# Infini-attention and sine/cosine FFN block: the second half of the FFN's matmuls moved behind the first half-tile's output, and the running memory summed in SBUF

## The chip, the cores and the metric

The kernel runs on the 8 cores of one Trainium2 chip. Each core takes one of the 8 batch entries, 4096 rows of 1024 numbers, with the same weights; the cores exchange nothing. The metric is the device time of one execution, in microseconds (us), of the slowest core. The engines are TensorE (PE in the profile), VectorE (DVE), ScalarE (ACT), GpSimd (POOL) and SyncE (SP), which issues most transfers.

## The reference

```python
xn = layernorm(x)                                    # over the last axis, no weights
q, k, v = heads of xn @ Wq, xn @ Wk, xn @ Wv         # 8 heads of 64, segments of L = 256 rows
gate = sigmoid(betas)
mem, z = 0, 1/64                                     # per head: 64x64 and 64x1
for each of the 16 segments:
    sq = elu(q_s) + 1
    att_mem = sq @ mem / (sq @ z)
    sk = elu(k_s) + 1
    mem = mem + sk.T @ v_s ;  z = z + sk.sum(rows)
    att = gate * att_mem + (1 - gate) * softmax(q_s @ k_s.T / 8) @ v_s
out = concatenated att @ Wo
ffn = sqrt((xn @ cos(theta + theta_noise))**2 + (xn @ sin(phi + phi_noise))**2)
y = x + out + ffn
```

All arrays are float32 and so is the result; the kernel multiplies in bf16 and sums in float32.

## The kernel before, in words

A core goes through 16 tiles t of 256 rows, one segment each. A tile has two halves u of 128 rows. Each engine has its own program, written out by hand, and the order in it is the order in which the engine works; counting semaphores tie the programs together. TensorE's results go to 8 PSUM banks, pb[0] to pb[7], each 128x512 float32. All of them are in use, so the order of the work is tied to who has emptied which bank.

For each tile, the steps are these (lines are those of the profile):

1. VectorE takes row statistics of x (L502 to L508), ScalarE makes the scale and shift of the normalisation from them (L272 to L279), VectorE writes the normalised rows, xn_bf (L515).
2. TensorE transposes them (L333) into banks 2 to 5, VectorE copies them out as xnT_sb (L523).
3. TensorE projects queries (L344, banks 2 and 3), keys (L355, banks 4 and 5) and values (L367, banks 2 and 3), and transposes the keys (L376). VectorE copies each out, and with ScalarE's exponentials makes sqT_bf (L538) and sk_bf (L553), the two elu + 1.
4. From the second tile on, VectorE converts the running memory, which TensorE keeps summing in banks 0 and 1 over all tiles, to bf16 in memz_bf (L562, L565). SyncE copies it to the other 64 partitions.
5. For each half u: TensorE makes the scores of all heads (L390) into banks 2 to 5. VectorE takes the maxima (L571, L576), ScalarE the exponentials with their sums (L295), VectorE divides (L580, L587) into pr_bf. TensorE transposes the probabilities (L402) into banks 2 to 5 again, and VectorE copies them to pT_sb (L598). Between its scores and its transposes TensorE has 32 matmuls of the FFN of the tile before: `ffn_mms(t_, t - 1, u)` (L111 to L126), 16 with the cosine weights and 16 with the sine weights, in banks 6 and 7, each pair of 8 waiting until ScalarE has copied out the one before (L136).
6. Then, for each half u, what is called the composing here: TensorE multiplies probabilities and values (L418) and the queries with the memory (L440). VectorE divides the latter and applies the gate (L609 to L625), TensorE transposes that (L449), VectorE blends the two (L630, L634), TensorE multiplies with Wo (L460), VectorE adds x (L646, L649) and raises s_r1. Both halves work in banks 2 to 5 and take turns.
7. TensorE adds this tile to the memory (L470, L478). VectorE adds the FFN of the tile before, magb, to the output (L156) and raises s_r2, after which SyncE stores the tile before.

The FFN's squares and their sum are GpSimd's (L241 to L248), the square root is ScalarE's, by a logarithm and an exponential (L146, L149, `ffn_mag`), both at the end of ScalarE's part of a tile. The last tile's FFN runs behind the loop. The program starts with some 170 us in which the weights are loaded and the cosines and sines taken.

The order at the centre of this document is that of steps 5 and 6 on TensorE and VectorE. TensorE's program has there:

```python
for u in range(2):
    # scores (L390)
    if t >= 1:
        ffn_mms(t_, t - 1, u)
    t_.wait_ge(s_pr, 2 * t + u + 1)
    # transposes of the probabilities (L402)
for u in range(2):
    t_.wait_ge(s_pte, 2 * t + 2)
    # composing (L418 to L460)
```

## Time and profile before

| what | value |
|---|---|
| median of the runs | 1574.78 us (1574.16 to 1575.41, 2 runs) |
| the profiled execution | 1575.2 us |
| its span on the slowest core | 1573.5 us (the other cores 1566.5 to 1572.0) |
| TensorE busy with matmuls | 764.7 us, 49% |
| VectorE busy | 690.6 us, 44% |
| ScalarE busy | 336.8 us, 21% |
| GpSimd busy | 221.6 us, 14% |
| mean granted TensorE clock, by core | 0.780 to 0.785 |

Span is the time from the first to the last instruction of a core; 1.7 us of the execution's own time lie outside it. Busy shares are means over the whole program, and matmuls are pipelined, so that a busy TensorE is not one at its peak. A row of a timeline says when an engine began a run of like instructions, how long the run took, and in brackets how long the engine had been idle before it and whose work ended that. The granted clock is a share of 2.4 GHz.

### The profile page before, as it was taken

What the parts mean: (1) busy time and instruction counts of PE and PEld (TensorE: products, weight loads), DVE (VectorE), ACT (ScalarE), POOL (GpSimd) and SP (SyncE); (2) the same over time, 40 slices, a digit from 0 to 9 for tenths busy, and PEclk for the clock granted to TensorE, in tenths of its full rate; (3) what the DMA queues carried; (4) which work ended last, traced back from release to release, by engine and by line L of the source; (5) the groups of instructions that cost most, each with busy time, mean ns of one, the idle gap of its engine ahead of it and who ended that gap; (6) DMA issues with size and microseconds to landing.
All of it is one profiled execution on the core that took longest, in us unless ns stands there. A gap on an engine that the chain in (4) does not pass through costs nothing.

```text
span 1573.5 us, 14737 instructions; the slowest of 8 cores (1566.5 to 1573.5 us)
## 1 busy us (share of the span) xinstructions
PE 764.7 (49%) x5125; PEld 425.0 (27%) x5125; DVE 690.6 (44%) x1409; ACT 336.8 (21%) x828; POOL 221.6 (14%) x127
## 2 busy tenths in 40 slices
PE   0000325646465555555463746555555546474654
PEld 0000213223242323232232424232323223242422
DVE  0000154555454545455455545454545545554541
ACT  0110120313122220403031222213030303122222
POOL 1010000111112030302111110203030111111023
PEclk9999956958687786869596868778686959686777
DMA  9446200010100101010101010010101010100001
GB/s 176 118 109 131 54 0 27 3 54 3 54 3 1 56 0 55 1 54 2 54 3 53 3 47 9 1 56 0 54 3 54 2 54 3 54 3 24 6 1 54
DMA packets 18122, 56.50 MB, mean 36 GB/s; under 512 B 1217, under 2 KB 5249, under 8 KB 18050
## 3 DMA queue, kind: packets, MB, share of 16 engines
q0 software_dynamic: 8000, 20.97, 6.5%
q1 hardware_dynamic: 10050, 34.59, 6.3%
q8 instruction: 42, 0.69, 0.2%
q14 instruction: 30, 0.25, 0.1%
HBM read 41.98 MB, written 16.78 MB: 37 GB/s over the span
## 4 chain that ended last, share of the span: by engine, by line
PE 38%; DVE 29%; ACT 12%; DMA 9%; issue 6%; DVEq 3%; ACTq 1%; POOL 1%; POOLq 0%
PE pb L121 9%; ACT e_bf L295 7%; PE pb L460 7%; PE pb L344 6%; DVE pT_sb L598 5%; DVE negm L571 4%; PE pb L355 4%; PE pb L367 4%; DMA stage<-th 3%; DVE xnT_sb L523 3%; DMA stage<-thn 2%; DVE attT_bf L634 2%; DMA stage<-phn 2%; DVE out_sb L156 2%; PE pb L402 2%
## 5 line engine op out<-in xcount | busy, mean ns | idle before, releaser
L241 POOL TENSOR_TENSOR stage<-fscr 128x1024 f32<-128x1024 bf16 x32 | 62.2, 1944 | 1153.3 <-ACT fscr L136 919.1
L121 PE MATMUL pb<-sin_r,xnT_sb 128*128 128x512 bf16 x512 | 142.4, 442 | 101.9 <-ACT fscr L136 101.9
L333 PE MATMUL pb<-ident_sb,xn_bf 128*128 128x128 bf16 x256 | 29.8, 310 | 298.7 <-DVE xn_bf L515 298.7
L295 ACT ACTIVATE e_bf<-pb,negms 128x256 bf16<-128x256 f32 x256 | 117.4, 485 | 192.1 <-DVE negms L576 192.1
L460 PE MATMUL pb<-wo_r,attT_bf 128*128 128x512 bf16 x256 | 111.2, 614 | 71.1 <-DVE attT_bf L634 71.1
L121 PE MATMUL pb<-cos_r,xnT_sb 128*128 128x512 bf16 x512 | 143.6, 445 | 0.0
L598 DVE CAST pT_sb<-pb 128x512 bf16<-128x512 f32 x128 | 79.4, 682 | 112.8 <-PE pb L402 112.8
L344 PE MATMUL pb<-xnT_sb,wq_b 128*128 128x256 bf16 x512 | 92.5, 365 | 45.2 <-DVE xnT_sb L523 45.2
L515 DVE TENSOR_SCALAR xn_bf<-x_sb,rstd,negmr 128x1024 bf16<-128x1024 f32 x32 | 24.5, 809 | 192.2 <-ACTq L281 192.2
L333 PEld LDWEIGHTS pb<-ident_sb,xn_bf 128*128 128x128 bf16 x256 | 26.0, 144 | 299.6 <-issue 299.6
L121 PEld LDWEIGHTS pb<-sin_r,xnT_sb 128*128 128x128 bf16 x512 | 54.6, 110 | 189.6 <-issue 152.1
L136 ACT ACTIVATE fscr<-pb 128x512 bf16<-128x512 f32 x128 | 73.1, 596 | 146.0 <-PE pb L121 133.1
L571 DVE TENSOR_REDUCE negm<-pb 128x2 f32<-128x512 f32 x128 | 79.5, 683 | 19.7 <-PE pb L390 19.7
L344 PEld LDWEIGHTS pb<-xnT_sb,wq_b 128*128 128x128 bf16 x512 | 65.5, 130 | 72.0 <-issue 49.0
L587 DVE TENSOR_SCALAR pr_bf<-e_bf,rdb 128x256 bf16<-128x256 bf16 x256 | 77.8, 377 | 2.9 <-issue 0.3
L121 PEld LDWEIGHTS pb<-cos_r,xnT_sb 128*128 128x128 bf16 x512 | 54.5, 111 | 80.7 <-issue 44.1
L390 PE MATMUL pb<-kT_bf,qT_bf 64*128 64x256 bf16 x256 | 21.9, 289 | 111.6 <-DVE sk_bf L553 67.8
L248 POOL TENSOR_TENSOR stage<-stage 128x1024 f32<-128x1024 f32 x32 | 74.9, 2340 | 4.6
L646 DVE TENSOR_TENSOR out_sb<-x_sb,pb 128x512 f32<-128x512 f32 x32 | 22.0, 687 | 120.4 <-PE pb L460 120.4
L245 POOL TENSOR_TENSOR stage<-fscr 128x1024 f32<-128x1024 bf16 x32 | 64.5, 2016 | 38.7 <-ACT fscr L136 32.7
L460 PEld LDWEIGHTS pb<-wo_r,attT_bf 128*128 128x128 bf16 x256 | 33.0, 138 | 131.8 <-issue 131.8
L283 ACT ACTIVATE scr<-scr 128x1024 f32<-128x1024 f32 x16 | 16.9, 1057 | 237.5 <-DVE scr L531 237.5
(85 smaller groups left out, 1121.3 us busy)
## 6 DMA issues: line engine op xcount, KB each, us to landing
x_sb<-x SPq DMA_DIRECT2D x16, 1024.0 KB, 5.2
y<-out_sb SPq DMA_DIRECT2D x16, 1024.0 KB, 5.4
stage<-th POOLq DMA_DIRECT2D x4, 1024.0 KB, 5.3
stage<-thn POOLq DMA_DIRECT2D x4, 1024.0 KB, 9.2
stage<-ph POOLq DMA_DIRECT2D x4, 1024.0 KB, 5.3
stage<-phn POOLq DMA_DIRECT2D x4, 1024.0 KB, 8.5
wq_b<-wq POOLq DMA_DIRECT2D x1, 1024.0 KB, 16.8
wk_b<-wk POOLq DMA_DIRECT2D x1, 1024.0 KB, 23.1
```

The lines of the kernel that those rows point to most:

```text
L121: li = t_.matmul(pb[6 + half][:, :], xnT_sb[:, ppf + 256 * dt + 128 * u: ppf + 256 * dt + 128 * u + 128], w_s[:, 1024 * dt + 512 * half: 1 ...
L136: sc.activation(fscr[:, 1024 * mi + 512 * half: 1024 * mi + 512 * half + 512], pb[6 + half][:, :], AF.Copy).then_inc(s_sqf, 1)
L245: g.tensor_mul(stage[:, 1024:2048], fscr[:, 1024:2048], fscr[:, 1024:2048])
L248: g.tensor_add(stage[:, 0:1024], stage[:, 0:1024], stage[:, 1024:2048]).then_inc(s_ss, 1)
L295: sc.activation(e1_bf[:, 2048 * u + 256 * h: 2048 * u + 256 * h + 256], sl, AF.Exp, bias=negms[:, c:c + 1], scale=0.125, accum_out=den[:, ...
L344: li = t_.matmul(pb[2 + mt // 2][:, 256 * (mt % 2): 256 * (mt % 2) + 256], wq_b[:, 512 * kt + 128 * mt: 512 * kt + 128 * mt + 128], xnT_sb ...
L355: li = t_.matmul(pb[4 + mt // 2][:, 256 * (mt % 2): 256 * (mt % 2) + 256], wk_b[:, 512 * kt + 128 * mt: 512 * kt + 128 * mt + 128], xnT_sb ...
L367: li = t_.matmul(pb[2 + u][:, :], xnT_sb[:, pp + 256 * kt + 128 * u: pp + 256 * kt + 128 * u + 128], wv_r[:, 512 * kt:512 * kt + 512], sta ...
L460: li = t_.matmul((bh0 if half == 0 else bh1)[:, :], attT_bf[:, 128 * ft:128 * ft + 128], wo_r[:, 1024 * ft + 512 * half: 1024 * ft + 512 * ...
L571: v.reduce_max(negm[:, 8 * u + 2 * j:8 * u + 2 * j + 2], pb[2 + j][:, :].rearrange("p (i c) -> p i c", c=256), axis=AX.X, negate=True)
L587: li = v.tensor_scalar_mul(pr_bf[:, 2048 * u + 256 * h:2048 * u + 256 * h + 256], e1_bf[:, 2048 * u + 256 * h:2048 * u + 256 * h + 256], r ...
L598: li = v.tensor_copy(dst, src)
```

## The change

The change reorders steps 5 and 6, gives the composing banks of its own, and moves and rewrites step 4.

On TensorE, scores, transposes of the probabilities and composing become the functions pescores, peprobsT and pecompose, and a tile calls them in the order pescores(0), FFN half 0, peprobsT(0), pescores(1), pecompose(0), FFN half 1, peprobsT(1), pecompose(1). VectorE's program is reordered to match: mx_pr (maxima and probabilities), pte (the copy of their transposes) and compose_dve run as mx_pr(0), pte(0), mx_pr(1), compose_dve(0), pte(1), compose_dve(1). ScalarE's and GpSimd's programs for a tile stay as they are.

The composing of half 0 uses banks 0, 1, 6 and 7, that of half 1 banks 2 to 5. Banks 6 and 7 are also the FFN's, so the composing of half 0 waits until ScalarE has copied out FFN half 0 (s_sqf), and `ffn_mms` has a new wait: each call waits for the residual addition before it (s_r1). The transposed input, the queries, keys and values use banks 0, 1, 2 and 5 in place of 2 to 5.

Banks 0 and 1 no longer hold the running memory. Each tile's contribution is made there by itself, and in the next tile, right behind the row statistics, VectorE adds it to mem32 and z32, float32 tensors in SBUF, and writes memz_bf from these. Two memsets of them on GpSimd come at the start.

The diff, cut: left out are lines that only replace a bank number, or only shift code into the new functions.

```diff
+    mem32 = sbt("mem32", [64, 512], F32)
+    z32 = sbt("z32", [64, 8], F32)
...
-        def ffn_mms(t_, tf, u):
+        def ffn_mms(t_, tf, u, r1wait):
             ppf = 2048 * (tf % 2)
+            t_.wait_ge(s_r1, r1wait)
...
+            g.memset(mem32[:, :], 0.0)
+            g.memset(z32[:, :], 0.0)
...
                 pp = 2048 * (t % 2)
+                xmap = [0, 1, 2, 5]
                 t_.wait_ge(s_xa, 2 * t + 2)
                 if t >= 1:
-                    t_.wait_ge(s_amn, 2 * t)
+                    t_.wait_ge(s_me, t)
+                    t_.wait_ge(s_r1, 2 * t)
                     t_.wait_ge(s_bl, 2 * t)
...
-                for u in range(2):
-                    t_.wait_ge(s_ve, 2 * t + 2)
+
+                def pescores(u):
                     t_.wait_ge(s_sk, t + 1)
...
-                    if t >= 1:
-                        ffn_mms(t_, t - 1, u)
+
+                def peprobsT(u):
                     t_.wait_ge(s_pr, 2 * t + u + 1)
...
-                for u in range(2):
-                    bank_ad = pb[2] if u == 0 else pb[4]
-                    t_.wait_ge(s_pte, 2 * t + 2)
-                    if u == 1:
-                        t_.wait_ge(s_bl, 2 * t + 1)
-                        t_.wait_ge(s_amn, 2 * t + 1)
-                        t_.wait_ge(s_r1, 2 * t + 1)
+
+                def pecompose(u):
+                    bank_ad = pb[0] if u == 0 else pb[2]
+                    bkA = pb[6] if u == 0 else pb[3]
+                    bkB = pb[7] if u == 0 else pb[4]
+                    bank_mt = pb[1] if u == 0 else pb[5]
+                    bh0 = pb[6] if u == 0 else pb[2]
+                    bh1 = pb[7] if u == 0 else pb[3]
+                    t_.wait_ge(s_pte, 2 * t + u + 1)
+                    t_.wait_ge(s_ve, 2 * t + u + 1)
...
                         t_.wait_ge(s_mcp, 16 * t)
+                        if u == 0:
+                            t_.wait_ge(s_sqf, 8 * (t - 1) + 4)
...
+                pescores(0)
                 if t >= 1:
-                    t_.wait_ge(s_me, t)
+                    ffn_mms(t_, t - 1, 0, 2 * t - 1)
+                peprobsT(0)
+                pescores(1)
+                pecompose(0)
+                if t >= 1:
+                    ffn_mms(t_, t - 1, 1, 2 * t + 1)
+                peprobsT(1)
+                pecompose(1)
+                t_.wait_ge(s_bl, 2 * t + 1)
                 for kt in range(2):
                     for h in range(8):
                         t_.matmul(pb[0][0:64, 64 * h:64 * h + 64],
...
-                                  start=(t == 0 and kt == 0 and h == 0),
-                                  stop=(t == nch - 1 and kt == 1 and h == 7),
+                                  start=(kt == 0 and h == 0),
+                                  stop=(kt == 1 and h == 7),
...
-            for u in range(2):
-                ffn_mms(t_, nch - 1, u)
+            ffn_mms(t_, nch - 1, 0, 2 * nch - 1)
+            ffn_mms(t_, nch - 1, 1, 2 * nch)
...
                 li.then_inc(s_ln, 1)
+                if t >= 1:
+                    v.wait_ge(s_md, t)
+                    v.tensor_add(mem32[:, :], mem32[:, :], pb[0][0:64, :])
+                    v.tensor_add(z32[:, :], z32[:, :], pb[1][0:64, 0:8])
+                    v.drain()
+                    mz3 = memz_bf[0:64, :].rearrange("p (h c) -> p h c", c=65)
+                    v.tensor_copy(mz3[:, :, 0:64],
+                                  mem32[:, :].rearrange("p (h c) -> p h c",
+                                                        c=64))
+                    v.tensor_scalar_add(mz3[:, :, 64:65],
+                                        z32[:, :].unsqueeze(2),
+                                        1.0 / 64.0).then_inc(s_me, 1)
                 v.wait_ge(s_lnc, t + 1)
...
-                if t >= 1:
-                    v.wait_ge(s_md, t)
-                    mz3 = memz_bf[0:64, :].rearrange("p (h c) -> p h c", c=65)
-                    v.tensor_copy(mz3[:, :, 0:64],
-                                  pb[0][0:64, :].rearrange("p (h c) -> p h c",
-                                                           c=64))
-                    v.tensor_scalar_add(mz3[:, :, 64:65],
-                                        pb[1][0:64, 0:8].unsqueeze(2),
-                                        1.0 / 64.0).then_inc(s_me, 1)
-                for u in range(2):
+                def mx_pr(u):
                     v.wait_ge(s_sc, 2 * t + u + 1)
...
+
+                mx_pr(0)
+                pte(0)
+                mx_pr(1)
+                compose_dve(0)
+                pte(1)
+                compose_dve(1)
+                if t >= 1:
                     ffn_dve(v, t - 1, 0)
                     ffn_dve(v, t - 1, 1)
```

How the rows stand on TensorE in a tile from the second on, before (pb are the PSUM banks, L390 the scores, L121 the FFN, L402 the transposed probabilities, L418 to L460 the composing):

```order
L390 MATMUL pb<-kT_bf,qT_bf 128x256 x8
L121 MATMUL pb<-cos_r,xnT_sb 128x512 x16
L121 MATMUL pb<-sin_r,xnT_sb 128x512 x16
L402 MATMUL pb<-ident_sb,pr_bf 128x128 x16
L418 MATMUL pb<-pT_sb,v_bf 64x128 x16
L440 MATMUL pb<-memz_bf,sqT_bf 128x65 x8
L449 MATMUL pb<-ident_sb,amn_bf 128x128 x4
L460 MATMUL pb<-wo_r,attT_bf 128x512 x8
L418 MATMUL pb<-pT_sb,v_bf 64x128 x16
```

These begin with the second half's scores. The same place in the changed kernel, whose line numbers differ (L392 scores, L124 FFN, L404 transposed probabilities, L423 to L464 composing):

```order
L392 MATMUL pb<-kT_bf,qT_bf 128x256 x8
L423 MATMUL pb<-pT_sb,v_bf 64x128 x16
L445 MATMUL pb<-memz_bf,sqT_bf 128x65 x8
L455 MATMUL pb<-ident_sb,amn_bf 128x128 x4
L464 MATMUL pb<-wo_r,attT_bf 128x512 x8
L124 MATMUL pb<-cos_r,xnT_sb 128x512 x16
L124 MATMUL pb<-sin_r,xnT_sb 128x512 x16
L404 MATMUL pb<-ident_sb,pr_bf 128x128 x16
L423 MATMUL pb<-pT_sb,v_bf 64x128 x16
```

The whole composing of half 0 has moved ahead of the FFN's second half, and the transposes of the second half's probabilities stand behind both.

VectorE between the row statistics and the copy of the transposed input, in the changed kernel (mem and z are mem32 and z32, and the lines from L527 to L534 stood as L562 and L565 ahead of the first maxima):

```order
L516 BN_STATS stat<-x_sb 128x6
L518 BN_STATS stat<-x_sb 128x6
L522 BN_AGGR smv<-stat 128x2
L527 TENSOR_TENSOR mem<-mem,pb 64x512
L528 TENSOR_TENSOR z<-z,pb 64x8
L531 CAST memz_bf<-mem 64x8x64
L534 TENSOR_SCALAR memz_bf<-z 64x8
L541 TENSOR_SCALAR xn_bf<-x_sb,rstd,negmr 128x1024 x2
```

Four operations stand where VectorE had none between the statistics and the normalisation.

## Rows read from the trace of the kernel before

**Rows 1.** The page, part 4: chain that ended last, share of the span by engine.

```profile
PE 38%; DVE 29%; ACT 12%; DMA 9%; issue 6%; DVEq 3%; ACTq 1%; POOL 1%; POOLq 0%
```

**Rows 2.** Waits: engine, line, waited for: us in total, times, longest.

```profile
DVE pT_sb L598 <- PE pb L402: 112.8, 32, 5.2
```

**Rows 3.** Timeline of VectorE, tile 8: start us, us, engine, line, operation [idle before].

```profile
906.78 1.66 DVE L587 TENSOR_SCALAR pr_bf<-e_bf,rdb 128x256 bf16<-128x256 bf16 x8
913.68 2.48 DVE L598 CAST pT_sb<-pb 128x512 bf16<-128x512 f32 x4 [5.24 <-PE pb L402]
917.29 0.18 DVE L609 RECIPROCAL rmb<-pb 128x4 f32<-128x4 f32 x1 [1.12 <-PE pb L440]
...
925.71 0.69 DVE L646 TENSOR_TENSOR out_sb<-x_sb,pb 128x512 f32<-128x512 f32 x1 [3.69 <-PE pb L460]
926.32 0.68 DVE L649 TENSOR_TENSOR out_sb<-x_sb,pb 128x512 f32<-128x512 f32 x1
928.12 0.18 DVE L609 RECIPROCAL rmb<-pb 128x4 f32<-128x4 f32 x1 [1.12 <-PE pb L440]
...
937.19 0.68 DVE L649 TENSOR_TENSOR out_sb<-x_sb,pb 128x512 f32<-128x512 f32 x1
```

**Rows 4.** Timeline of TensorE, tile 8, same columns.

```profile
865.97 5.89 PE L344 MATMUL pb<-xnT_sb,wq_b 128*128 128x256 bf16 x32 [2.80 <-DVE xnT_sb L523]
871.70 3.66 PE L355 MATMUL pb<-xnT_sb,wk_b 128*128 128x256 bf16 x32
...
884.05 5.31 PE L121 MATMUL pb<-cos_r,xnT_sb 128*128 128x512 bf16 x16
...
899.61 3.63 PE L121 MATMUL pb<-cos_r,xnT_sb 128*128 128x512 bf16 x16
907.38 5.30 PE L121 MATMUL pb<-sin_r,xnT_sb 128*128 128x512 bf16 x16 [4.14 <-ACT fscr L136]
912.52 1.06 PE L402 MATMUL pb<-ident_sb,pr_bf 128*128 128x128 bf16 x16
916.31 0.64 PE L418 MATMUL pb<-pT_sb,v_bf 128*64 128x128 bf16 x16 [2.74 <-DVE pT_sb L598]
...
922.16 3.37 PE L460 MATMUL pb<-wo_r,attT_bf 128*128 128x512 bf16 x8 [2.22 <-DVE attT_bf L634]
927.14 0.64 PE L418 MATMUL pb<-pT_sb,v_bf 128*64 128x128 bf16 x16 [1.61 <-DVE out_sb L649]
...
932.91 3.57 PE L460 MATMUL pb<-wo_r,attT_bf 128*128 128x512 bf16 x8 [2.21 <-DVE attT_bf L634]
```

**Rows 5.** Timeline of TensorE after the last tile.

```profile
1535.57 5.60 PE L121 MATMUL pb<-cos_r,xnT_sb 128*128 128x512 bf16 x16
1541.01 3.62 PE L121 MATMUL pb<-sin_r,xnT_sb 128*128 128x512 bf16 x16
```

**Rows 6.** Timeline of VectorE, tile 8: normalisation, memory, first reduction.

```profile
859.40 1.53 DVE L515 TENSOR_SCALAR xn_bf<-x_sb,rstd,negmr 128x1024 bf16<-128x1024 f32 x2 [1.68 <-ACTq L281]
...
883.26 0.68 DVE L562 CAST memz_bf<-pb 64x512 bf16<-64x512 f32 x1
883.86 0.17 DVE L565 TENSOR_SCALAR memz_bf<-pb 64x8 bf16<-64x8 f32 x1
884.23 2.48 DVE L571 TENSOR_REDUCE negm<-pb 128x2 f32<-128x512 f32 x4 [0.19 <-PE pb L390]
```

**Rows 7.** Timeline of VectorE, tile 0.

```profile
226.72 1.66 DVE L587 TENSOR_SCALAR pr_bf<-e_bf,rdb 128x256 bf16<-128x256 bf16 x8
...
234.63 0.18 DVE L609 RECIPROCAL rmb<-pb 128x4 f32<-128x4 f32 x1 [1.66 <-PE pb L440]
```

**Rows 8.** Timeline of GpSimd, start of the program.

```profile
1.05 0.53 POOL L205 MEMSET memz_bf<- 128x520 bf16 x1 [0.35 <-POOLq L22]
```

**Rows 9.** Timeline of ScalarE, tile 8: the second square root's end.

```profile
923.96 1.06 ACT L149 ACTIVATE magb<-stage 128x1024 bf16<-128x1024 f32 x1
```

**Rows 10.** Windows: span, us, busy by engine, granted clock (PEclk), DMA share, GB/s.

```profile
916.30:937.87 21.57, 11.24 (x99) 5.59 (x100) 9.67 (x25) 2.20 (x2) 6.02 (x3) 0.63 0.00 1
```

More of the change, by code:

```diff
@@ L343, in _ @@
                     for kt in range(NKT):
-                        li = t_.matmul(pb[2 + mt // 2][:, 256 * (mt % 2):
+                        li = t_.matmul(pb[mt // 2][:, 256 * (mt % 2):
                                                   256 * (mt % 2) + 256],
@@ L362, in _ @@
                 t_.wait_ge(s_qte, t + 1)
-                if t == 0:
-                    t_.wait_ge(s_wg, 64)
                 for u in range(2):
                     for kt in range(NKT):
-                        li = t_.matmul(pb[2 + u][:, :],
+                        li = t_.matmul(pb[u][:, :],
                                   xnT_sb[:, pp + 256 * kt + 128 * u:
@@ L375, in _ @@
                     for ft in range(4):
-                        li = t_.matmul(pb[4 + u][:, 128 * ft:128 * ft + 128],
+                        li = t_.matmul(pb[2 if u == 0 else 5][:, 128 * ft:
+                                                              128 * ft + 128],
                                   kT_bf[:, 256 * ft + 128 * u:
@@ L481, in _ @@
                                   onesk_bf[:, :],
-                                  start=(t == 0 and kt == 0 and h == 0),
-                                  stop=(t == nch - 1 and kt == 1 and h == 7),
+                                  start=(kt == 0 and h == 0),
+                                  stop=(kt == 1 and h == 7),
                                   skip_group_check=True)
                 li.then_inc(s_md, 1)
-            for u in range(2):
-                ffn_mms(t_, nch - 1, u)
+            ffn_mms(t_, nch - 1, 0, 2 * nch - 1)
+            ffn_mms(t_, nch - 1, 1, 2 * nch)
         @blk.vector
@@ L533, in _ @@
                 v.wait_ge(s_kt, t + 1)
-                v.tensor_copy(kT_bf[:, 0:512], pb[4][:, :])
+                v.tensor_copy(kT_bf[:, 0:512], pb[2][:, :])
                 v.tensor_copy(kT_bf[:, 512:1024],
@@ L591, in _, with pte, compose_dve @@
                     li.then_inc(s_pr, 1)
+                def pte(u):
                     v.wait_ge(s_pt, 2 * t + u + 1)
                     for j in range(4):
-                        src = pb[2 + j][:, :].rearrange(
+                        src_ = pb[2 + j][:, :].rearrange(
                             "p (i kt q) -> p i kt q", i=2, kt=2)
-                        dst = pT_sb[:, 2048 * u:2048 * u + 2048].rearrange(
+                        dst_ = pT_sb[:, 2048 * u:2048 * u + 2048].rearrange(
                             "p (kt h q) -> p h kt q", kt=2, h=8)[:, 2 * j:2 * j + 2]
-                        li = v.tensor_copy(dst, src)
+                        li = v.tensor_copy(dst_, src_)
                     li.then_inc(s_pte, 1)
-                for u in range(2):
-                    bkA = pb[3] if u == 0 else pb[5]
-                    bkB = pb[4] if u == 0 else pb[2]
-                    bank_mt = pb[5] if u == 0 else pb[3]
-                    bank_ad = pb[2] if u == 0 else pb[4]
+                def compose_dve(u):
+                    bkA = pb[6] if u == 0 else pb[3]
+                    bkB = pb[7] if u == 0 else pb[4]
+                    bank_mt = pb[1] if u == 0 else pb[5]
+                    bank_ad = pb[0] if u == 0 else pb[2]
                     v.wait_ge(s_am, 2 * t + u + 1)
@@ L653, in _ @@
                                  bh1[:, :]).then_inc(s_r1, 1)
-                if u == 1 and t >= 1:
+                mx_pr(0)
[5 more added lines that the diff above has]
+                if t >= 1:
                     ffn_dve(v, t - 1, 0)
```

33 lines of the change are left out of this document (14 added, 19 removed).

## The prediction

> **What bounds the kernel now.** I read four views in this order. First the chain of work that ended last [rows 1]: TensorE has 38% of it, VectorE 29%, ScalarE 12%, and no engine is near full, so the loop is a chain of handovers. What counts is how long it takes to go once round the sixteen tiles, not the busy time of any engine. Second the waits [rows 2]: VectorE waits 112.8 us in 32 waits for the transposed probabilities, 5.2 us at the longest. The reader should see in the timeline [rows 3, 4] that the two halves of a tile are not alike: behind the second softmax VectorE waits 5.24 us for that transpose (913.68), because TensorE is still in the sine matmuls of the FFN (907.38 to 912.68), while the probabilities had been ready since 906.78 + 1.66 = 908.44. Third, the cosine matmuls of that second FFN half run at 899.61, beside VectorE's maximum and ScalarE's exponentials; they cost the chain nothing. Fourth, the clock of TensorE, below.
>
> Names for the rest: tile t, row half u (0 or 1), "FFN(u)" the 32 matmuls of 128x512 (cosine 16, sine 16) of tile t-1, "pT(u)" the 16 probability transposes, "compose(u)" the stretch from the reciprocals at L609 to the residual addition at L649. Times are those of tile 8 unless said.
>
> **The change, part by part.**
>
> *Removed.* On VectorE, compose(0) now stands right behind the second half's probabilities, and its input is early: TensorE has issued the attention and memory matmuls of u=0 behind the second scores, and VectorE reaches its reciprocal 0.98 us after such matmuls start (916.31 to 917.29 in [rows 3, 4]), long before the exponentials are done. Before, from the end of the probabilities (908.44) to the first reciprocal (917.29) lie 8.85 us [rows 3]; back to back it is about 0.1, so 8.75 us go. Between the residual addition of u=0 (926.32 + 0.68 = 927.00) and the reciprocal of u=1 (928.12) lie 1.12 us, which are replaced by the stretch below. Gone in all: 9.87 us.
>
> *Added.* FFN(1) now stands behind compose(0) on TensorE and waits for its residual addition, since both use banks 6 and 7. Behind FFN(1), in TensorE's order, are pT(1), the attention and memory matmuls of u=1 and everything that ends the tile; VectorE has nothing left but the copy of pT(1), so it waits too. So FFN(1), of which the cosine half was free, is now wholly on the chain. From the end of the addition (927.00) to the reciprocal of u=1: 0.14 to the first matmul (as 927.00 to 927.14), F for FFN(1), less 0.16 because the transposes start before its modelled end (912.68 against 912.52), 1.06 for pT(1), 0.10 to the copy (913.58 to 913.68), 2.48 for the copy, 0.15 to the attention matmuls (916.16 to 916.31), 0.98 from there to the reciprocal (916.31 to 917.29). Sum F + 4.75 us. Per tile the change costs F + 4.75 - 9.87 = F - 5.12 us.
>
> *What F is.* Before never runs FFN(1) like this inside the loop, so I bound it. Sixteen of these matmuls take 3.63 us where the clock is at 2.4 GHz (899.61), 0.216 us each, and eight of the same shape take 3.57 us at 1.2 GHz (932.91), 0.43 each [rows 4]. Low end: both halves as at 899.61, 3.63 + 3.63 - 0.16 = 7.10. High end: both with a slow part, as the cosine of FFN(0) (5.31) and the sine of FFN(1) (5.30, after 4.14 us idle): 10.45. All at 1.2 GHz would be 4 x 3.42 + 0.15 = 13.8 (3.42 is the 3.57 less a tail of 0.15), but nowhere do 32 such matmuls stay slow. The nearest row is the end of the program [rows 5]: there the same 32 matmuls run back to back after the same projection at 1.2 GHz, 1535.57 to 1541.01 + 3.62 = 1544.63, so 9.06 us. I take F = 9.06. TensorE is idler ahead of it than anywhere now: in the time from the second scores to the probabilities' end (899.61 to 908.44, 8.8 us) and then in compose(0) (917.29 to 927.00, 9.7 us), 18.5 us together, it has only the attention and memory matmuls, 4 transposes and the 8 projection matmuls. Net per tile 9.06 - 5.12 = +3.94; bounds +1.98 and +5.33; the 13.8 would be +8.7.
>
> *The memory.* Before, two VectorE operations convert the memory from PSUM behind the keys' ELU. The matmuls of the scores run beside them, and the reduction at 884.23 starts after 0.19 us of waiting for them [rows 6], so taking them away gains nothing (0 to 0.1). The change puts four operations between the statistics and the normalisation: an addition of 64x512 with a PSUM operand (0.69, as the 128x512 addition at 925.71 in [rows 3]), the small one of 64x8 (0.17, as at 883.86), the copy to bf16 (0.68, the row at 883.26 with a PSUM source) and another small one. Issued as closely as VectorE's other work (925.71 to 926.32: an operation of 0.69 holds up the next by 0.61) and with one drain, 0.6 + 0.2 + 0.6 + 0.2 = 1.6 to 1.9 us. In that place, ahead of 859.40, VectorE is idle 1.68 us for ScalarE's rstd [rows 6]. So it costs -0.1 to +0.5; I take +0.1. If ScalarE's part were not there, all 1.7 us would count. The copy now has source and destination in SBUF. The Trainium skill ("VectorE: DVE Perf Modes", Mode 2x_2P) says that such a one-source copy moves two elements per cycle, and that a PSUM operand prevents it; by it the copy would take roughly half of 0.68 and the cost would be 0 instead of 0.1 per tile, 1.5 us in all. No row of before shows such a copy.
>
> *The first tile* has no FFN. There [rows 7] the probabilities end at 226.72 + 1.66 = 228.38 and the reciprocal comes at 234.63: 6.25 us, of which 6.15 go, and the 1.12. In their place stand 2.48 + 0.15 + 0.98 and at most 0.3 of waiting for pT(1), which now runs under the additions: 3.9. Net -3.4 us. *The start:* two more memsets on GpSimd ahead of the first weight transfers, by the one of 128x520 (0.53, [rows 8]) together 0.3 to 1.0; I take 0.5. The other bank numbers of the projections, and the dropped waits that had long been met, cost nothing: q, k and v are read by VectorE in the same order, and TensorE waits there for the same copies.
>
> *The late square root.* FFN(1) ends later, so magb comes later. From the end of FFN(1) (912.68) to the second magb (923.96 + 1.06 = 925.02) pass 12.34 us [rows 4, 9]. From there to the end of the tile's last residual addition pass -0.16 + 1.06 + 0.10 + 2.48 + 0.15 + 10.73 (927.14 to 937.19 + 0.68) = 14.36. It stays hidden, but with 2.0 us to spare, where there were 12.8 (925.02 to 937.87).
>
> **The sum.** Against the profiled execution, 1575.2 us (1573.5 of span and 1.7 around it; the median of the runs is 1574.8, 0.4 below): fifteen tiles x (3.94 + 0.1) = 60.6, less 3.4, plus 0.5, is +57.7: 1632.9 us. With the low bounds 15 x 1.98 - 3.4 + 0.3 = +27: 1602. With the high ones 15 x (5.33 + 0.5) - 3.4 + 1.0 = +85: 1660. A change of this kernel can be told from none at about 2%, 31.5 us, so from 1606.7 up.
>
> **Rivals.**
>
> *Warm FFN(1).* The projection of u=0 takes 3.37 us where that of u=1 takes 3.57 [rows 4]: its last matmul already ran at 2.4 GHz, and the attention matmuls after it took 0.64. If that holds when FFN(1) follows 1.5 us later, F = 7.10 and the time is about 1603. Against it: the sine of FFN(1) started fast as well and still took 5.30, so the clock fell again in it; and the wider idle stretch ahead of the projection is new. The Trainium skill ("TensorE: Matmul & The Clock Gate", What's actually happening) says that the engine is throttled by default and activity releases it; by that rule the projection pays and FFN(1) profits, F = 7.10. The row at 922.16 agrees with it, no row has FFN(1) behind it.
>
> *Colder.* The granted clock from 916.30 to 937.87 is 0.63 [rows 10], close to all slow. If FFN(1) starts slow, warms and falls again, F = 10.45, and where more ramps fall badly (attention matmuls of u=1 at 1.06 instead of 0.64, say) 0.4 more: 15 x (5.33 + 0.5) gives 1660; all slow, 15 x 8.8 gives 1704.
>
> *Not slower: a tile that runs wholly at 2.4 GHz.* One mechanism: if the rearrangement lets TensorE keep its high clock, the slow parts go: queries 5.89 against 3.66 of the keys (2.2), cosine of FFN(0) 5.31 against 3.63 (1.7), the two projections 3.37 and 3.57 against 8 x 0.216 + 0.15 = 1.88 (1.5 and 1.7), together 7.1 us [rows 4]. With F = 7.10 the tile is 1.98 - 7.1 = -5.1 us, 15 tiles 77 and with the first 80 less: about 1495. It decides from the point where more than 1.98 us of these 7.1 come back with a fast FFN(1). Against it: the change takes TensorE's work away from the second softmax and leaves longer idle stretches, before which the clock falls in every tile now.
>
> *The square root becomes the end.* If GpSimd's and ScalarE's 12.34 us grew by more than the 2.0 us to spare, the additions of magb would wait; each further us is 15 us, say 1 us: 1648. GpSimd meets the same VectorE work at the same distance as now, so I hold it unlikely.
>
> **Chances.** Forecast, with FFN(1) partly slow: 0.70. Warm: 0.12, nearly all of it inside 2%. Colder: 0.13. Square root: 0.02. High clock throughout: 0.03, two thirds of it beyond 2%. So faster 0.02, within 2% 0.10, slower 0.88. The range 1604 to 1660 leaves out most of the warm case and the worst of the cold one.
>
> **What would show it.** Each step has a place in the profile after. VectorE's reciprocal of u=0 within 0.2 us of the probabilities' end. TensorE's second block of cosine matmuls released by VectorE's residual addition, 32 in a row without a gap of ScalarE, F between 8 and 10. VectorE's wait for pT(1) of F + 1 or some 10 us in each of 15 tiles, the largest wait of the loop, against 5.24. Starts of the cosine of FFN(0) about 89.3 us apart instead of 85.3. The four memory operations within ScalarE's 1.7 us, with the normalisation released by ScalarE or at most 0.3 late. I am wrong if pT(1) comes before FFN(1) has ended, if VectorE finds other work in that wait, or if the period stays under 87.4.

## The result and the profile after

The changed kernel takes 1628.23 us (median of 9 runs, 1624.09 to 1637.6), the kernel before 1574.84. The ratio is 1.034, with a 95% interval of 1.032 to 1.037: slower by 53 us. Forecast were 1632.9 and a range of 1604 to 1660. The profiled execution took 1628.4 us, its slowest core 1626.5.

The chain of the page's part 4, to set beside [rows 1], hardly changes by engine; inside TensorE's share the FFN goes from 9% (L121 in the page of before) to 12%.

```profile
PE 39%; DVE 30%; DMA 9%; ACT 9%; issue 6%; DVEq 3%; ACTq 3%; POOL 1%; POOLq 0%
PE pb L124 12%; PE pb L464 7%; PE pb L349 6%; DVE pT_sb L619 5%; ACT e_bf L300 5%; DVE negm L590 4%; PE pb L358 3%; PE pb L368 3%; DMA stage<-th 3%; ACTq L304 3%; DVE xnT_sb L549 2%; DMA stage<-thn 2%; DVE attT_bf L656 2%; DMA stage<-phn 2%; DVE out_sb L159 2%
```

The waits say more (engine, line, whom it waited for: us in all, times, longest). VectorE's wait for the transposed probabilities is 181.2 us in place of 112.8 [rows 2], and its longest 11.2 us in place of 5.2. TensorE has a new wait in each of 15 tiles, for the residual addition.

```profile
DVE pT_sb L619 <- PE pb L404: 181.2, 32, 11.2
...
PE pb L124 <- DVE out_sb L671: 26.0, 15, 2.1
```

Tile 8 on VectorE, to set beside [rows 3]. The reciprocal of u=0 (930.82) follows the probabilities (929.25 + 1.66 = 930.91) at once, where 8.85 us lay between. Then the loss: from the addition's end (940.75) to the copy of pT(1) VectorE idles 9.73 us. The four memory operations stand from 880.24 on and have ended at 881.55, and the normalisation still waits for ScalarE.

```profile
880.24 0.65 DVE L527 TENSOR_TENSOR mem<-mem,pb 64x512 f32<-64x512 f32 x1
880.82 0.15 DVE L528 TENSOR_TENSOR z<-z,pb 64x8 f32<-64x8 f32 x1
881.04 0.42 DVE L531 CAST memz_bf<-mem 64x512 bf16<-64x512 f32 x1
881.38 0.17 DVE L534 TENSOR_SCALAR memz_bf<-z 64x8 bf16<-64x8 f32 x1
882.00 1.53 DVE L541 TENSOR_SCALAR xn_bf<-x_sb,rstd,negmr 128x1024 bf16<-128x1024 f32 x2 [0.45 <-ACTq L286]
...
929.25 1.66 DVE L606 TENSOR_SCALAR pr_bf<-e_bf,rdb 128x256 bf16<-128x256 bf16 x8
930.82 0.18 DVE L631 RECIPROCAL rmb<-pb 128x4 f32<-128x4 f32 x1
...
940.07 0.68 DVE L671 TENSOR_TENSOR out_sb<-x_sb,pb 128x512 f32<-128x512 f32 x1
950.48 2.48 DVE L619 CAST pT_sb<-pb 128x512 bf16<-128x512 f32 x4 [9.73 <-PE pb L404]
954.19 0.18 DVE L631 RECIPROCAL rmb<-pb 128x4 f32<-128x4 f32 x1 [1.23 <-PE pb L445]
...
963.27 0.68 DVE L671 TENSOR_TENSOR out_sb<-x_sb,pb 128x512 f32<-128x512 f32 x1
```

The same tile on TensorE, to set beside [rows 4]. FFN(1) runs from 941.00 to 945.86 + 3.62 = 949.48, so F is 8.48 us, in one piece, released by the addition; pT(1) is behind it. The cosine takes 5.02, so it starts at 1.2 GHz; the sine's 3.62 is all at 2.4.

```profile
921.53 0.62 PE L392 MATMUL pb<-kT_bf,qT_bf 64*128 64x256 bf16 x8 [2.74 <-DVE pT_sb L619]
...
935.72 3.57 PE L464 MATMUL pb<-wo_r,attT_bf 128*128 128x512 bf16 x8 [2.22 <-DVE attT_bf L656]
941.00 5.02 PE L124 MATMUL pb<-cos_r,xnT_sb 128*128 128x512 bf16 x16 [1.71 <-DVE out_sb L671]
945.86 3.62 PE L124 MATMUL pb<-sin_r,xnT_sb 128*128 128x512 bf16 x16
949.31 1.06 PE L404 MATMUL pb<-ident_sb,pr_bf 128*128 128x128 bf16 x16
953.22 0.64 PE L423 MATMUL pb<-pT_sb,v_bf 128*64 128x128 bf16 x16 [2.85 <-DVE pT_sb L619]
```

A measure for the experiments: from the second scores to the end of the tile's last addition it took 937.87 - 899.06 = 38.81 us before, the start being this row, and takes 963.95 - 921.53 = 42.42 after, 3.61 more.

```profile
899.06 0.62 PE L390 MATMUL pb<-kT_bf,qT_bf 64*128 64x256 bf16 x8 [2.73 <-DVE pT_sb L598]
```

Over all 15 tiles, from the first FFN matmul to the FFN behind the loop, the trace of before has 1251.5 us (284.10 to 1535.57) and that of after 1309.4 (279.49 to 1588.92): 58 us, 3.9 per tile.

### The profile page after: what moved, and what is told of

The parts are those of the page before. It is cut to its first block, busy times and chain, and to the rows that moved or that the text cites. A ratio compares the mean times of both kernels' runs of the same rounds, so it can differ in the third digit from the quotient of the medians.

```text
span 1626.5 us, 14798 instructions; the slowest of 8 cores (1615.6 to 1626.5 us)
## 1 busy us (share of the span) xinstructions
PE 758.2 (47%) x5125; PEld 421.5 (26%) x5125; DVE 694.9 (43%) x1439; ACT 338.5 (21%) x828; POOL 222.7 (14%) x129
## 4 chain that ended last, share of the span: by engine, by line
PE 39%; DVE 30%; DMA 9%; ACT 9%; issue 6%; DVEq 3%; ACTq 3%; POOL 1%; POOLq 0%
PE pb L124 12%; PE pb L464 7%; PE pb L349 6%; DVE pT_sb L619 5%; ACT e_bf L300 5%; DVE negm L590 4%; PE pb L358 3%; PE pb L368 3%; DMA stage<-th 3%; ACTq L304 3%; DVE xnT_sb L549 2%; DMA stage<-thn 2%; DVE attT_bf L656 2%; DMA stage<-phn 2%; DVE out_sb L159 2%
## 5 line engine op out<-in xcount | busy, mean ns | idle before, releaser
L124 PE MATMUL pb<-cos_r,xnT_sb 128*128 128x512 bf16 x512 | 164.8, 494 | 26.0 <-DVE out_sb L671 26.0
L619 DVE CAST pT_sb<-pb 128x512 bf16<-128x512 f32 x128 | 79.5, 683 | 181.2 <-PE pb L404 181.2
L464 PE MATMUL pb<-wo_r,attT_bf 128*128 128x512 bf16 x256 | 114.3, 626 | 71.8 <-DVE attT_bf L656 71.8
L124 PE MATMUL pb<-sin_r,xnT_sb 128*128 128x512 bf16 x512 | 117.4, 383 | 41.5 <-ACT fscr L139 41.5
L349 PE MATMUL pb<-xnT_sb,wq_b 128*128 128x256 bf16 x512 | 90.7, 360 | 44.9 <-DVE xnT_sb L549 44.9
L455 PE MATMUL pb<-ident_sb,amn_bf 128*128 128x128 bf16 x128 | 18.7, 300 | 192.5 <-DVE amn_bf L647 192.5
L124 PEld LDWEIGHTS pb<-cos_r,xnT_sb 128*128 128x128 bf16 x512 | 59.7, 121 | 133.8 <-issue 109.5
L124 PEld LDWEIGHTS pb<-sin_r,xnT_sb 128*128 128x128 bf16 x512 | 49.4, 98 | 106.9 <-issue 51.1
L392 PE MATMUL pb<-kT_bf,qT_bf 64*128 64x256 bf16 x256 | 22.4, 292 | 111.6 <-DVE sk_bf L580 67.8
L464 PEld LDWEIGHTS pb<-wo_r,attT_bf 128*128 128x128 bf16 x256 | 32.8, 137 | 132.8 <-issue 132.8
```

What stands on the lines that cost most here:

```text
L124: li = t_.matmul(pb[6 + half][:, :], xnT_sb[:, ppf + 256 * dt + 128 * u: ppf + 256 * dt + 128 * u + 128], w_s[:, 1024 * dt + 512 * half: 1 ...
L349: li = t_.matmul(pb[mt // 2][:, 256 * (mt % 2): 256 * (mt % 2) + 256], wq_b[:, 512 * kt + 128 * mt: 512 * kt + 128 * mt + 128], xnT_sb[:, ...
L464: li = t_.matmul((bh0 if half == 0 else bh1)[:, :], attT_bf[:, 128 * ft:128 * ft + 128], wo_r[:, 1024 * ft + 512 * half: 1024 * ft + 512 * ...
L619: li = v.tensor_copy(dst_, src_)
```

## The experiments

All times are medians; each kernel ran beside the kernel before (1573.3 to 1573.4 us there), and its ratio is to that one, with a 95% interval. For the changed kernel the ratio is 1.034.

**The transposes of u=1 ahead of FFN(1).**

```diff
                 pecompose(0)
+                peprobsT(1)
                 if t >= 1:
                     ffn_mms(t_, t - 1, 1, 2 * t + 1)
-                peprobsT(1)
                 pecompose(1)
```

> The changed kernel with the transposes of the second half's probabilities moved ahead of FFN(1), behind compose(0). Theory (FFN(1) stands whole on the chain, with the transposes, their copy and the attention matmuls behind it): the transposes and the 2.48 us copy now run under FFN(1), so from the residual addition to the reciprocal of u=1 there are 0.14 + 8.5 + 0.98 = 9.6 us in place of 13.3. That is 3.7 us less per tile, 55 in all: about 1573, no slower than before. Rival (the loss is in the colder TensorE clock or in the new banks and the moved memory, not in the order): nothing of that is touched, so 1620 or more.

1566.05 us, ratio 0.995 (0.993 to 0.997). Moving 16 small matmuls across 32 large ones takes back the whole loss and a little more (7 us, 0.5%, under the kernel before): the copy of pT(1) now lies under FFN(1). On TensorE:

```profile
914.66 1.88 PE L404 MATMUL pb<-ident_sb,pr_bf 128*128 128x128 bf16 x16
916.62 3.61 PE L124 MATMUL pb<-cos_r,xnT_sb 128*128 128x512 bf16 x16
920.07 3.62 PE L124 MATMUL pb<-sin_r,xnT_sb 128*128 128x512 bf16 x16
923.61 0.64 PE L423 MATMUL pb<-pT_sb,v_bf 128*64 128x128 bf16 x16
```

It is 7 us better than expected, because FFN(1) behind the transposes runs wholly at 2.4 GHz in this tile (7.07 us, where 8.5 was expected), 21 us over 15 tiles, of which a part goes again, on the query matmuls (98.3 us in all against 90.7) and on the wait named below. Yet the mean granted clock of a core is lower than before, 0.742 to 0.758 against 0.780 to 0.785, and the loss is gone all the same: a colder TensorE by itself is not what costs the 53 us. The time to spare for the square root is used up here, as the prediction's last rival had it for a longer one: the second addition of magb waits for ScalarE.

```profile
935.86 1.23 DVE L159 TENSOR_TENSOR out_sb<-out_sb,magb 128x1024 f32<-128x1024 f32 x1 [0.38 <-ACT magb L152]
```

**FFN(1) put back behind the second scores.**

```diff
                 pescores(1)
+                if t >= 1:
+                    ffn_mms(t_, t - 1, 1, 2 * t)
                 pecompose(0)
-                if t >= 1:
-                    ffn_mms(t_, t - 1, 1, 2 * t + 1)
                 peprobsT(1)
...
-                            t_.wait_ge(s_sqf, 8 * (t - 1) + 4)
+                            t_.wait_ge(s_sqf, 8 * (t - 1) + 8)
```

> The changed kernel with FFN(1) put back between the second scores and compose(0); new banks, memory in SBUF and the order of the composing stay. Theory: the cosine half is free again beside the softmax; compose(0) waits for the sine's end and reads its first reciprocal some 14.5 us after the second scores, the composing then takes 9.7 us, the copy of pT(1) 2.5 and 1.1 follow, and the second composing 9.8: 37.9 us against 38.8 before, so -0.9 per tile, -3.4 in the first tile: about 1558. Rival (banks and memory cost the time): it stays over 1610.

1568.5 us, ratio 0.996 (0.994 to 0.998). New banks, memory and the order of the composing are all kept, and the loss is gone, so none of them costs it. It is 10 us more than expected. VectorE's first reciprocal comes 14.97 us after the second scores (892.86), not 14.5, as banks 6 and 7 are only free when ScalarE has copied out the sine (a wait of 0.38 us ahead of the memory matmuls). From the first residual addition to the second reciprocal it takes 4.07 us, not 3.6. And the four terms of the expectation add up to 37.6 us, not to the 37.9 that it gives; 38.53 are measured.

```profile
907.83 0.18 DVE L631 RECIPROCAL rmb<-pb 128x4 f32<-128x4 f32 x1 [5.59 <-PE pb L445]
```

**The cosine of FFN(1) cut, in both kernels.** In all tiles but the last, the two cosine groups of FFN(1) are one matmul each.

```diff
+                    one = u == 1 and mi == 0 and tf < nch - 1
-                    for dt in range(NKT):
+                    for dt in (range(NKT - 1, NKT) if one else range(NKT)):
```

> The changed kernel in which each of the two cosine groups of FFN(1) is one matmul instead of eight, in all tiles but the last (14 matmuls of 128x512 less per tile; those products are left out). Theory: FFN(1) is on the chain, so they are paid: F falls from 8.5 to 5.5 or 6, 2.5 to 3 us per tile, 37 to 45 in all: 1583 to 1591. Rival (FFN(1) is hidden and the loss lies elsewhere): 1628 unchanged.

> The same 14 matmuls left out in the kernel before. Theory: there they run beside the softmax and are free, so 1575 unchanged, at most some us either way by the clock (the sine may start colder: up to 1.5 us per tile, 22 in all). Rival (TensorE's work counts wherever it stands): 3 us per tile less here as well, about 1530.

In the changed kernel 1608.31 us, ratio 1.021 (1.015 to 1.026): 20 us less, half of what was expected. In the kernel before 1579.47, ratio 1.002 (1.000 to 1.005): nothing, or a little more. The same 14 matmuls are free there and paid here. Why only half comes back shows in the rows of the changed kernel: the cosine is gone, but the sine that took 3.62 us now takes 5.30, since it is now the first to run, and it waits 0.62 us for ScalarE. F is 6.51, 2.0 us less, which would be 30 us. Most of the rest goes at another place: the sine of the next FFN(0) takes 5.08 us in most tiles of this core, where it took 3.61, and the transposes behind it come later. The cores differ much here, with spans from 1568.9 to 1609.2 us over the four executions (1615.6 at the least in the changed kernel), and the time is that of the slowest; on a quick core (core 6) several tiles have the sine of FFN(1) at 3.61 us.

```profile
906.67 5.08 PE L125 MATMUL pb<-sin_r,xnT_sb 128*128 128x512 bf16 x16 [2.46 <-ACT fscr L140]
...
934.86 0.59 PE L125 MATMUL pb<-cos_r,xnT_sb 128*128 128x512 bf16 x2 [1.71 <-DVE out_sb L672]
936.07 5.30 PE L125 MATMUL pb<-sin_r,xnT_sb 128*128 128x512 bf16 x16 [0.62 <-ACT fscr L140]
```

**All of FFN(1) cut.** The same edit with `one = u == 1 and tf < nch - 1`, so cosine and sine.

> The changed kernel in which each of the four groups of FFN(1) is one matmul instead of eight, in all tiles but the last (28 matmuls of 128x512 less per tile; those products are left out). The stretch from the residual addition to the transposes should shrink from 8.5 us to about 2 (two matmuls, a wait for ScalarE, two more). Theory (FFN(1) is on the chain): 6.4 us per tile, 96 in all, of which a part comes back as colder clock in the other stages, as where the cosine alone was cut (3 expected, 1.3 got): 1532 to 1565, so under the kernel before. Rival (the loss is elsewhere): over 1610.

1568.11 us, ratio 0.998 (0.996 to 1.000): 60 us less than the changed kernel, a little over the forecast's upper end of 1565. VectorE's wait for pT(1) is 4.17 us in place of 9.73. The 5.6 us gained there would make 83 us; a part is lost again behind it, by the colder clock (attention matmuls 1.06 in place of 0.64; the transposes' 1.89 in place of 1.06 is already in the 4.17) and in m2t (1.34 to 1.74 us in place of 0.69, 12 us over the 15 tiles), on which more below. The mean granted clock is 0.72, the lowest of all these kernels, and the loss is gone nevertheless.

```profile
916.34 2.48 DVE L620 CAST pT_sb<-pb 128x512 bf16<-128x512 f32 x4 [4.17 <-PE pb L405]
```

**The memory part alone,** on the kernel before: mem32 and z32, the four operations behind the statistics, start and stop in each tile, two memsets.

> The kernel before with only the memory part of the change: contributions summed in mem32 and z32 in SBUF, the four VectorE operations between the statistics and the normalisation, the two memsets. Theory: they fit into the 1.7 us in which VectorE waits for ScalarE's rstd there, and the place they leave was hidden: 1574 to 1577, as before. Rival (VectorE's extra work is paid): 1.4 us per tile for the moved operations, 1595 or more.

1572.31 us, ratio 0.999 (0.998 to 1.001): it costs nothing.

**Filler matmuls to keep the clock up.** Into the changed kernel, with nobody reading the results: first 32 behind the memory matmuls of compose(0) and 6 behind its transposes, then 42, 8 and another 7 behind its projection.

```diff
                     li.then_inc(s_am, 1)
+                    if t >= 1 and u == 0:
+                        t_.wait_ge(s_ve, 2 * t + 2)
+                        for i in range(32):
+                            t_.matmul(pb[1][:, :], ident_sb[:, :],
+                                      cos_r[:, 512 * (i % 16):
+                                            512 * (i % 16) + 512],
+                                      start=True, stop=True)
```

> The changed kernel with filler matmuls of 128x512 whose results nobody reads, on TensorE in the idle time of compose(0): 32 behind the memory matmuls (into bank 1, overwritten after), 6 behind the four transposes (into bank 6, overwritten after). They end before TensorE's next work is due if the clock is at 2.4 GHz (32 x 0.216 = 6.9 of 10.0 us idle, 6 x 0.216 = 1.3 of 2.2). Theory (the loss is FFN(1)'s place, of which the clock is the smaller part): the projection of u=0 goes from 3.57 to 1.9 and F from 8.5 to 7.1, 3.1 us per tile, 46 in all: about 1582, still no faster than before. Rival (the clock is the whole of the loss): 1575 or less with FFN(1) fast. If the fillers run slow they delay the tile, and it is over 1628.

> As the first run with filler matmuls, whose pause of 3.0 us before the four transposes let the clock fall again (F 8.9, projection 3.57): now 42 fillers behind the memory matmuls of compose(0), 8 behind its transposes, 7 behind its projection (into bank 0, overwritten after), so that TensorE has next to no pause from the second scores to FFN(1). Theory (place first, clock second): the projection takes 1.9 and F 7.1 us, together 3.1 us per tile off 1628: 1582 to 1590, still no faster than before. Rival (the clock is the whole loss): 1575 or less with F = 7.1. If F stays at 8.5 or more, this says nothing of either.

The first takes 1618.61 us, ratio 1.027 (1.024 to 1.030): 10 us less than the changed kernel, where 46 were expected. In tile 8 it missed what it was for: the fillers ran fast, but behind them come a pause of 2.96 us, the four transposes and six fillers, and the projection and the cosine were as slow as without them.

```profile
916.26 7.08 PE L454 MATMUL pb<-cos_r,ident_sb 128*128 128x512 bf16 x32
926.31 0.38 PE L462 MATMUL pb<-ident_sb,amn_bf 128*128 128x128 bf16 x4 [2.96 <-DVE amn_bf L661]
...
928.91 3.57 PE L478 MATMUL pb<-wo_r,attT_bf 128*128 128x512 bf16 x8 [0.72 <-DVE attT_bf L670]
934.20 5.42 PE L124 MATMUL pb<-cos_r,xnT_sb 128*128 128x512 bf16 x16 [1.71 <-DVE out_sb L685]
```

But tile 8 is an exception, one of three. The pause is there in every tile but the first, and in 12 of 15 tiles of this core the cosine takes 3.61 us and the projection 1.9 to 2.9. In just these 12 tiles VectorE's m2t, the product of reciprocals and gate in compose(1), takes 2.2 to 2.4 us in place of 0.69, 20 us in all: FFN(1) ends earlier, and GpSimd's work on its results now lies beside that product. This is what ate the gain; tile 7:

```profile
844.81 3.61 PE L124 MATMUL pb<-cos_r,xnT_sb 128*128 128x512 bf16 x16 [1.71 <-DVE out_sb L685]
...
857.17 1.89 POOL L250 TENSOR_TENSOR stage<-fscr 128x1024 f32<-128x1024 bf16 x1
857.18 2.43 DVE L648 TENSOR_TENSOR m2t<-rmb,g_tile 128x512 f32<-128x512 f32 x1
```

(The expectation of the second kernel reads the first by tile 8 alone.)

The second takes 1598.84 us (1590.99 to 1605.2 in four runs), ratio 1.017 (1.012 to 1.021). Here F is 925.27 + 3.62 - 921.82 = 7.07 and the projection 1.89, all at 2.4 GHz:

```profile
918.22 1.89 PE L478 MATMUL pb<-wo_r,attT_bf 128*128 128x512 bf16 x8 [0.50 <-DVE attT_bf L677]
919.95 1.67 PE L487 MATMUL pb<-cos_r,ident_sb 128*128 128x512 bf16 x7
921.82 3.61 PE L124 MATMUL pb<-cos_r,xnT_sb 128*128 128x512 bf16 x16 [0.20 <-DVE out_sb L692]
925.27 3.62 PE L124 MATMUL pb<-sin_r,xnT_sb 128*128 128x512 bf16 x16
```

Still it is slower than the kernel before, with TensorE faster than it was there: the mean granted clock is 0.82, and the projection of 1.89 us took 3.37 before. So the warm clock gives 29 us back, but that is not its share of the loss. 29 us is less than the 46 expected, for two reasons. In 8 of the 15 tiles m2t takes 2.15 us, 12 us in all. And in the same 8 tiles the fillers run partly slow and delay the tile themselves, some 6 us in all, as the row that groups all of the 42s shows, 151.8 / 15 = 10.1 us per tile where 9.24 would be fast. These side effects are 18 of the 25 us by which the kernel is over the one before, so it does not decide alone between place and clock; the transposes moved ahead and FFN(1) cut, which lose nothing at a lower granted clock, do.

```profile
L454 PE MATMUL pb<-cos_r,ident_sb 128*128 128x512 bf16 x630 | 151.8, 405 | 0.0
```

**FFN(1) spread over idle time.** compose(0) leaves banks 6 and 7 to the FFN, and the four groups of eight go where TensorE waits; the call behind compose(0) is gone. (Left out of the diff: `ffn_mms` takes the groups as an argument and no longer waits for s_r1, and the tile's memory matmuls do so instead.)

```diff
-                    bkA = pb[6] if u == 0 else pb[3]
-                    bkB = pb[7] if u == 0 else pb[4]
+                    bkA = pb[2] if u == 0 else pb[3]
+                    bkB = pb[3] if u == 0 else pb[4]
...
-                    bh0 = pb[6] if u == 0 else pb[2]
-                    bh1 = pb[7] if u == 0 else pb[3]
+                    bh0 = pb[1] if u == 0 else pb[2]
+                    bh1 = pb[0] if u == 0 else pb[3]
...
                     t_.wait_ge(s_sq, t + 1)
+                    if u == 0:
+                        if t >= 1:
+                            ffn_mms(t_, t - 1, 1, (0, 1))
+                        t_.wait_ge(s_e1, 2 * t + 2)
...
                     li.then_inc(s_am, 1)
+                    if u == 0 and t >= 1:
+                        ffn_mms(t_, t - 1, 1, (2,))
...
                     li.then_inc(s_amt, 1)
+                    if u == 0 and t >= 1:
+                        ffn_mms(t_, t - 1, 1, (3,))
```

> The changed kernel's order of composing kept, but banks 6 and 7 given back to the FFN alone: compose(0) takes the memory matmuls into banks 2 and 3 (behind a wait for the second exponentials) and its projection into banks 1 and 0. FFN(1) is then spread over idle time of TensorE: cosine behind the second scores, the two sine groups behind the memory matmuls and behind the four transposes of compose(0); the transposes of the second probabilities follow the projection. Theory (the gain of composing early is real, and only FFN(1)'s place ate it): from the second scores to the tile's last residual addition 30 to 33 us in place of 38.8 before and 42.4 after, 6 to 9 us per tile less than before, and -3.4 in the first: 1440 to 1482, say 1468. Rival (the early composing brings nothing by itself, the gain is eaten elsewhere): 1560 or more.

1482.94 us, ratio 0.944 (0.938 to 0.950): 90 us under the kernel before, where the changed kernel is 53 over it. From the second scores (931.13) to the last addition it is 33.16 us. The cosine runs beside the softmax, the sine's groups in two gaps of compose(0), and the projection behind them runs at 2.4 GHz:

```profile
932.26 3.63 PE L125 MATMUL pb<-cos_r,xnT_sb 128*128 128x512 bf16 x16
...
939.45 2.49 PE L125 MATMUL pb<-sin_r,xnT_sb 128*128 128x512 bf16 x8 [0.54 <-ACT fscr L140]
...
942.90 2.44 PE L125 MATMUL pb<-sin_r,xnT_sb 128*128 128x512 bf16 x8
945.33 1.89 PE L471 MATMUL pb<-wo_r,attT_bf 128*128 128x512 bf16 x8
```

**The sine of FFN(0) spread too,** one group behind peprobsT(0), one behind pescores(1).

> As the run before it, and the sine groups of FFN(0) moved behind the transposes of the first probabilities and behind the second scores. In the kernel before those transposes wait for the sine of FFN(0) 0.7 us longer than for VectorE. Theory: 0.7 us per tile less than the spread kernel, 10 in all, about 1458; if the sine group behind the second scores delays ScalarE's second exponentials, up to nothing or some us more.

1492.65 us, ratio 0.948 (0.945 to 0.951): not faster. The transposes of u=0 no longer follow matmuls but 5.19 us of idle time and take 1.86 us, not 1.06, in all 15 tiles; the gain of 0.7 went there, and the query matmuls took 91.8 us in all where the spread kernel has 84.6.

```profile
934.69 1.86 PE L405 MATMUL pb<-ident_sb,pr_bf 128*128 128x128 bf16 x16 [5.19 <-DVE pr_bf L616]
```

**The gate folded.** The spread kernel has a new cost: VectorE's product of reciprocals and gate, m2t, is 1.44 us in the mean in place of 0.69. This edit does without it. In the lines left out the two products for amn_bf take the reciprocals themselves, and the gate comes in here:

```diff
-                    v.tensor_tensor(m2t[:, :], ...)
-                    v.drain()
...
-                    v.tensor_copy(amT_sb[:, :], bank_mt[:, :])
+                    v.tensor_tensor(amT_sb[:, :].rearrange("p (f q) -> p f q",
+                                                           q=128),
+                                    bank_mt[:, :].rearrange("p (f q) -> p f q",
+                                                            q=128),
+                                    gcol[:, 0:4].unsqueeze(2).broadcast_to(
+                                        [128, 4, 128]), ALU.mult)
```

> The spread kernel without VectorE's product of reciprocals and gate (m2t, 32 of 1.44 us mean in the spread kernel, 2.4 us where GpSimd's addition runs beside it, against 0.69 in the changed kernel): the reciprocals are multiplied in directly, and the gate, constant along a row after the transposes, is applied in the operation that copies them out of PSUM. Theory (that product stands on the chain and collides with GpSimd): 1.44 + 0.08 us 32 times is 49 us less, 1434; down to 20 less if the collision moves to another operation or the clock is colder. Rival (it is hidden): 1483.

1446.85 us, ratio 0.919 (0.918 to 0.921): 36 us under the spread kernel, within the 20 to 49 expected, and the fastest version. The multiplying copy costs what the copy did (692 ns).

```profile
L652 DVE TENSOR_TENSOR amT_sb<-pb,gcol 128x512 bf16<-128x512 f32 x32 | 22.1, 692 | 31.4 <-PE pb L460 31.4
```

## Why the prediction was right

The sum said +57.7 us and +53 were measured. Step by step, in tile 8:

- *Removed, between the probabilities and the reciprocal of u=0:* 8.75 forecast, 8.94 measured (from 8.85 to -0.09).
- *Added, from the addition to the reciprocal of u=1:* F + 4.75 with F = 9.06, 13.81 in all; measured 940.75 to 954.19 = 13.44, with F = 8.48. The rest was 4.96, because two handovers took 0.11 more each: FFN(1) starts 0.25 us after the addition, not 0.14, and the attention matmuls 0.26 after the copy (952.96 to 953.22), not 0.15.
- *Composing of u=0:* taken as unchanged, it is 930.82 to 940.75 = 9.93 against 9.71, as the projection is now wholly at 1.2 GHz (3.57, not 3.37). The prediction had that row as the case for a warm FFN(1). It named the longer idle time ahead of it as an argument against, but left out of its sum what that idle time does to the projection itself.
- *F:* the nearest row (9.06) was a little high; the mean of the 15 tiles is 8.65. In 12 of 15 tiles the cosine takes 5.0 to 5.4 us; in two it takes 6.5, so that F is 10.0, the colder rival, and in one 3.6, the warm one. The choice between 7.10 and 10.45 was right, and so was the reason given.

```profile
671.70 6.54 PE L124 MATMUL pb<-cos_r,xnT_sb 128*128 128x512 bf16 x16 [1.71 <-DVE out_sb L671]
678.07 3.62 PE L124 MATMUL pb<-sin_r,xnT_sb 128*128 128x512 bf16 x16
```

```profile
1207.69 3.61 PE L124 MATMUL pb<-cos_r,xnT_sb 128*128 128x512 bf16 x16 [1.71 <-DVE out_sb L671]
```

- *The memory:* +0.1 per tile forecast, 0 measured, 1.5 us too much in the sum. The operations took 1.31 us together, from 880.24 to 881.55, as the copy took 0.42, not 0.68. There the rule of the Trainium skill ("VectorE: DVE Perf Modes", Mode 2x_2P) was nearer than the row with a PSUM source: two elements per cycle with both operands in SBUF, and the trace now agrees.
- *The first tile:* -3.4 forecast; from the probabilities to the reciprocal of u=1 it took 17.03 us before (228.38 to 245.41) and 14.01 after, 3.0 less.
- *The start:* +0.5 forecast. The two memsets moved the first weight transfer from 2.74 to 3.24 us, as said, but the first normalisation came at 178.78 in place of 179.04: the loading, whose end differs by more than that between the cores (173.7 to 179.4 us before, 174.1 to 179.6 after), hid it.
- *The square root:* 2.0 us to spare forecast, 2.1 measured: its second magb is ready at 961.85, the last addition ends at 963.95.

```profile
960.79 1.06 ACT L152 ACTIVATE magb<-stage 128x1024 bf16<-128x1024 f32 x1
```

Per tile +3.86 in place of the 4.04 forecast; fifteen times the difference is 3 us of the 5 that the sum was too high, the start most of the rest. That the sum came so near is in part luck: F, the memory and the removed stretch were some 0.7 us per tile too dear, the two handovers and the projection 0.4 too cheap. The period, by the starts of the cosine of FFN(0), is 89.4 us in the mean (279.49 to 1530.78 in 14 periods), where 89.3 was forecast and anything under 87.4 would have been a sign of error.

The rivals fell where they were tested. That new banks or memory cost the time is refuted by the two kernels that keep them and lose nothing. That the colder clock is the loss is refuted by the kernels that grant TensorE still less than the kernel before, 0.76 with the transposes first and 0.72 with FFN(1) cut, and lose nothing. What the prediction did not say is how cheap the remedy is: it saw that pT(1) stood behind FFN(1) and priced it (the 1.06 and 2.48 in its sum), but not that exchanging the two would take the whole loss back.

## What to carry to other kernels

When work that filled a gap is moved, look for where it lands in the order of its engine: 32 matmuls that were half free became 8.5 us on the chain because the one thing VectorE needed next stood behind them. Putting the small operation that another engine waits for ahead of the bulk was worth 62 us here, and cutting the bulk into pieces of the size of the gaps, which needs PSUM banks of its own, 145 us. Price such a move from a row in which the same matmuls run after the same idle time, since their clock depends on what the engine did before.

## What the runs showed of the hardware

Leaving out matmuls can give back less than their time: 14 of them at 0.216 us or more, 3.0 us and up, gave 1.3 us per tile on the slowest core, because others then run at 1.2 GHz in their place, those that now come first (5.30 us in place of 3.62) and those of the next FFN(0) (5.08 in place of 3.61). And after 7.08 us of fast fillers, a pause of 2.96 us and 1.9 us of transposes and further fillers, the projection of eight matmuls took 2.7 to 2.9 us in most tiles, where 1.89 is fast: the clock had fallen for a part of it. In tile 8 and the last it and the cosine behind it were both slow, in 12 of 15 tiles the cosine was fast.

GpSimd held VectorE up in the spread kernel. VectorE's m2t, with both inputs in SBUF, started at 953.17 and took 2.38 us; GpSimd's addition, started at 952.66, ended at 955.00, and m2t at 955.55. In the first kernel with fillers it is the same: GpSimd from 857.17 to 859.06, m2t from 857.18 to 859.61, again 0.55 us later. In the changed kernel, where m2t takes 0.69 us in all 32 cases, the order is the other way round: m2t starts first (954.52), and GpSimd's operation of 1.89 us takes 2.19.

```profile
953.17 2.38 DVE L640 TENSOR_TENSOR m2t<-rmb,g_tile 128x512 f32<-128x512 f32 x1
```

```profile
952.66 2.34 POOL L254 TENSOR_TENSOR stage<-stage 128x1024 f32<-128x1024 f32 x1
```

The Trainium skill ("SBUF — State Buffer", Who interferes with whom) says that a VectorE instruction with two SBUF inputs contends with a GpSimd instruction that reads SBUF, and one with at most one such input, outside the two-port modes, does not. The runs agree: the product for amn_bf, which reads one input from PSUM and one from SBUF, takes 0.42 us beside GpSimd's operation (954.77 to 956.96) and 0.42 at 931.90, where GpSimd does nothing.

```profile
954.77 2.19 POOL L250 TENSOR_TENSOR stage<-fscr 128x1024 f32<-128x1024 bf16 x1
955.28 0.42 DVE L644 TENSOR_TENSOR amn_bf<-pb,m2t 128x256 bf16<-128x256 f32 x1
```

The probabilities take 3.29 us for u=0, beside GpSimd, and 1.66 for u=1, without, in the kernel before and in the changed one. That this is GpSimd's doing too was not tried.
